# A two-layer decoder on one core: a new order of the steps of all engines, and the first mixture's loops turned into steps

### What is the reference?

```python
x = x + _L0_attn_ref(_layernorm(x), ...)                  # gated recurrence, then a gated MLP of 512
x = x + _L0_xattn_ref(_layernorm(x), ctx, ctx, mask, ...) # 16 heads of 8, rotary, key mask
x = x + _L0_ffn_ref(_layernorm(x), ...)                   # first mixture
x = x + _L1_attn_ref(_layernorm(x), ...)                  # sparse attention: 24 queries chosen per head
x = x + _L1_xattn_ref(ctx, ctx, _layernorm(x), mask, ...) # 16 heads of 8, full mask
x = x + _L1_ffn_ref(_layernorm(x), ...)                   # second mixture: one of 8 experts, hidden 512

def _L0_ffn_ref(x, ...):
    shared = down(silu(gate(x)) * up(x))                  # hidden 256
    scores, indices = top_k(sigmoid(x @ router_w.T + routing_bias), 2)
    w = scores / sum(scores)
    combined = sum over the 2 chosen of 8 experts of w * down_e(silu(gate_e(x)) * up_e(x))
    return shared + combined
```

### Which lines change?

The steps of `WOVEN` and `LATE` stand in a new order on all engines; `FRONT` is unchanged. The loops of the first half's 23 tiles (PE, ACT, DVE) become steps: DVE's first three weight copies (`gc.0` before) are now `tc.0` to `tc.2` in `WOVEN`, and the rest opens `LATE`. POOL's scatters, which stood as `fa.0` and `fb.0` (four sequences each, two scatters a sequence) and in a loop, become `sc.0` to `sc.15` in `WOVEN`; the building of the sparse attention's masks, which stood between the tables on POOL, becomes `ow.0`, `ow.1` (in `WOVEN`) and `ow.2` (in `LATE`). SP's loop of transfers for the first attention is unrolled. A few waits name the steps that the order guaranteed before.

```diff
-                with sp.Fori(0, NSTEP // 3) as i:
-                    for p in range(3):
-                        load_stack(a, i * 3 + (p + 2), (p + 2) % 3)
-                        store_m(a, i * 3 + (p + 1), (p + 1) % 3)
+                for n in range(2, NSTEP):
+                    load_stack(a, n, n % 3)
+                    store_m(a, n - 1, (n - 1) % 3)
...
+            def owns(part):
+
+                chain.settle()
+                if part == 0:
+                    g.wait_ge(w_loaded[3], W_LOADS[3])
+                    link(g.tensor_scalar(negthr[:, :], thr[:, :], -1.0, None, ALU.mult))
+                    g.memset(own_q, 0.0)
+                    link(g.memset(own_o, 1.0))
+                own_qh = own_q.rearrange("p (h u) -> p h u", h=H)
+                for d in range(part * DH // 2, (part + 1) * DH // 2) if part < 2 else []:
+                    link(g.affine_select(out=own_qh, in_=own_qh, compare_op=ALU.not_equal, fill=SCALE, base=-H * d,
+                                         pattern=[[-1, H], [0, NTOP]], channel_multiplier=1))
...
+                g.sem_inc(owns_ready, 1)
+
+            def token_rows(b):
 
                 g.wait_ge(zero0_stored, 32)
-                g.wait_ge(dve_front, after("ps.0"))
-                for b in range(part * HB // 2, (part + 1) * HB // 2):
-                    scatter(b, 0)
+                g.wait_ge(dve_front, after("ps.%d" % (b // HB)))
+                scatter(b, b // HB)
...
             attention(0)
-            pe.wait_ge(act_front, after("nt.3"))
-            slots_in(0)
-            for x in range(NT0):
-                gate_up(x)
-                k, q = group_of(x)
-                if q == 0:
-                    slots_in(k + 1)
-                if x >= 2:
-                    expert_down(x - 2)
             attention(2)
...
 WOVEN = {
     "PE": """
...
-            o1.6 sg.0 X0.7 V2.7 V3.7 cu.0 su.0 o0.7 tr.2 sg.1 X1.7 ro.2 o1.7 po.3 su.1 bk.3 so.0 so.1 sg.2
-            su.2 tr.3 ro.3 so.2 sg.3 su.3 cu.1 so.3
...
+            bk.2 V2.6 o0.6 B0.7 B1.7 V3.6 B2.7 X1.6 V0.7 B3.7 V1.7 o1.6 X0.7 su.0 cu.0 sg.0 tr.2 V2.7 V3.7 ro.2
+            X1.7 o0.7 o1.7 sg.1 po.3 bk.3 su.1 so.0 sg.2 so.1 tr.3 su.2 sg.3 ro.3 su.3 cu.1 so.2 so.3
...
     "DVE": """
...
-            x4.7 x5.7 x6.7 x7.7 P0.7 lg.1 E0.7 N0.6 ta.0 tb.0 N1.6 ad.2 sa.2 sb.2 N0.7 nr.2 cc.0 ps.0 te.0
-            N1.7 hd.0 gc.0 lg.2 hd.1 ad.3 sa.3 sb.3 sd.0 sd.1 nr.3 hd.2 lg.3 sd.2 ta.1 tb.1 hd.3 cc.1 ps.1
-            te.1 sd.3 wt.0
...
+            P0.7 E0.7 N0.6 ad.2 ta.0 sa.2 sb.2 N1.6 tb.0 N0.7 nr.2 cc.0 ps.0 N1.7 hd.0 te.0 ad.3 sa.3 sb.3 hd.1
+            lg.2 nr.3 sd.0 sd.1 hd.2 lg.3 tc.0 tc.1 ta.1 tb.1 wt.0 hd.3 cc.1 ps.1 sd.2 sd.3 tc.2 te.1
...
     "POOL": """
-            c0.0 c1.0 c0.1 c1.1 c0.2 c1.2 c0.3 c1.3 c0.4 rs.0 c1.4 c0.5 c1.5 rs.1 c0.6 c1.6 c0.7 c1.7 rs.2
-            fa.0 rs.3 fb.0
+            c0.0 c1.0 c0.1 c1.1 ow.0 ow.1 c0.2 c1.2 c0.3 c1.3 c0.4 c1.4 rs.0 c0.5 c1.5 rs.1 c0.6 c1.6 c0.7 rs.2
+            c1.7 sc.0 sc.1 sc.2 rs.3 sc.3 sc.4 sc.5 sc.6 sc.7 sc.8 sc.9 sc.10 sc.11 sc.12 sc.13 sc.14 sc.15
...
 LATE = {
     "PE": """
...
+            tk.0 tg.0 tg.1 tg.2 tk.1 td.0 tg.3 tg.4 td.1 tg.5 tg.6 td.2 td.3 tk.2 td.4 td.5 tg.7 tk.3 tg.8 tg.9
+            td.6 td.7 tg.10 tg.11 tk.4 td.8 td.9 td.10 td.11 tg.12 tg.13 tg.14 td.12 td.13 td.14 tg.15 tg.16
+            td.15 tk.5 td.16 tg.17 tg.18 tg.19 tg.20 tg.21 tk.6 td.17 td.18 td.19 td.20 tg.22 tg.23 td.21 td.22
...
```

More of the change, by code:

```diff
@@ L371, in place @@
             return 2 + n if kind == "cnt" else n // 2
-        ORDER = {eng: FRONT[eng] + [s for s in WOVEN[eng] if not of_attention(s) and s[:2] not in ("fa", "fb")]
+        ORDER = {eng: FRONT[eng] + [s for s in WOVEN[eng] if not of_attention(s) and s[:3] not in ("sc.", "ow.", "tc.")]
                  + [s for s in LATE[eng] if s[:-2] in SIGNALS[eng]]
@@ L795, in attention @@
                             copies(int(s[3]), int(s[1]))
-                        elif s in ("fa.0", "fb.0"):
-                            first_rows("ab".index(s[1]))
+                        elif s[:3] == "sc.":
+                            token_rows(int(s[3:]))
+                        elif s[:3] == "ow.":
+                            owns(int(s[3:]))
                         else:
@@ L817, in attention @@
                             scatter_out(int(n))
+                        elif kind == "sc":
+                            token_rows(int(n))
+                        elif kind == "ow":
+                            owns(int(n))
                         else:
@@ L826, in scatter @@
                                          y_tok[:, b, :], None).then_inc(slots_scattered[h], 16)
-            def first_rows(part):
+            def owns(part):
[9 more added lines that the diff above has]
+                                         pattern=[[-1, H], [0, NTOP]], channel_multiplier=1))
+                for c in range(NC) if part == 2 else []:
+                    own_oc = own_o[:, c * D:(c + 1) * D].rearrange("p (h d) -> p h d", h=H)
+                    link(g.affine_select(out=own_oc, in_=own_oc, compare_op=ALU.is_ge, fill=0.0, base=128 * c,
+                                         pattern=[[-NTOP, H], [0, DH]], channel_multiplier=1))
+                    link(g.affine_select(out=own_oc, in_=own_oc, compare_op=ALU.is_ge, fill=0.0, base=NTOP - 1 - 128 * c,
+                                         pattern=[[NTOP, H], [0, DH]], channel_multiplier=-1))
+                g.sem_inc(owns_ready, 1)
+            def token_rows(b):
                 g.wait_ge(zero0_stored, 32)
-                g.wait_ge(dve_front, after("ps.0"))
-                for b in range(part * HB // 2, (part + 1) * HB // 2):
-                    scatter(b, 0)
+                g.wait_ge(dve_front, after("ps.%d" % (b // HB)))
+                scatter(b, b // HB)
             def mixture_step(kind, n):
@@ L875, in front_step @@
                 elif kind == "qsplit":
-                    g.wait_ge(dve_front, after("qrope1.%d" % n))
+                    g.wait_ge(dve_front, after("qrope0.%d" % n, "qrope1.%d" % n))
                     split(g, chain, "qp0", 1, n // 2, True, pool_front)
@@ L887, in _ @@
             attention(0)
[L888 to L908, removed]
             attention(2)
@@ L1153, in group_nT @@
                     act.wait_ge(gu_done, lo2 + n2)
+                else:
+                    act.wait_ge(pe_front, after("su.1", "ro.1"))
                 act.activation(nT[:, k % 2, 0:n * S], T[:, 0:n * S], ACT.Copy).then_inc(slots_nT, 1)
@@ L1563, in own_queries @@
             def own_queries(b):
-                v.wait_ge(owns_ready, 1)
+                v.wait_ge(owns_ready, 3)
                 v.wait_ge(gu_ready, N0)
@@ L1782, in mixture_step @@
                                          ALU.mult))
-                elif kind == "gc":
-                    for x in range(NGU - 1):
-                        gu_copy(x)
                 elif kind == "hd":
@@ L1797, in _ @@
             attention(0)
-            for x in range(NT0):
-                gu_copy(x + NGU - 1)
-                expert_product(x)
             attention(2)
@@ L2136, in slots_in @@
                     pe.wait_ge(slots_nT, k)
+                else:
+                    pe.wait_ge(act_front, after("nt.3"))
                 for j in range(n):
@@ L2421 @@
     "PE": """
[L2422 to L2426, removed]
@@ L2432 @@
-            su.2 tr.3 ro.3 so.2 sg.3 su.3 cu.1 so.3
+            A0.0 A1.0 A2.0 A3.0 A4.0 A5.0 A6.0 A7.0 A0.1 M0.0 A1.1 A2.1 A3.1 A4.1 A5.1 A6.1 A7.1 B0.0 B1.0 B2.0
+            M0.1 V0.0 V1.0 B3.0 A0.2 X0.0 V2.0 V3.0 A1.2 A2.2 o0.0 B0.1 B1.1 A3.2 A4.2 X1.0 V0.1 A5.2 A6.2 V1.1
+            A7.2 o1.0 B2.1 B3.1 A0.3 A1.3 M0.2 X0.1 V2.1 V3.1 o0.1 A2.3 A3.3 A4.3 X1.1 A5.3 B0.2 B1.2 V0.2 A6.3
+            A7.3 o1.1 po.0 V1.2 A0.4 A1.4 B2.2 B3.2 X0.2 A2.4 A3.4 M0.3 o0.2 V2.2 bk.0 A4.4 V3.2 B0.3 B1.3 A5.4
@@ new lines @@
+            A6.4 B2.3 A7.4 X1.2 V0.3 V1.3 o1.2 M0.4 A0.5 V2.3 B3.3 X0.3 A1.5 V3.3 o0.3 A2.5 B0.4 B1.4 A3.5 A4.5
+            X1.3 A5.5 V0.4 V1.4 A6.5 A7.5 o1.3 po.1 B2.4 tr.0 A0.6 A1.6 M0.5 B3.4 A2.6 A3.6 X0.4 V2.4 V3.4 ro.0
+            A4.6 A5.6 bk.1 o0.4 B0.5 A6.6 A7.6 B1.5 B2.5 X1.4 V0.5 V1.5 o1.4 B3.5 A0.7 A1.7 X0.5 V2.5 M0.6 tr.1
+            V3.5 A2.7 A3.7 X1.5 B0.6 o0.5 B1.6 A4.7 A5.7 B2.6 A6.7 ro.1 V0.6 o1.5 A7.7 B3.6 V1.6 M0.7 po.2 X0.6
+            bk.2 V2.6 o0.6 B0.7 B1.7 V3.6 B2.7 X1.6 V0.7 B3.7 V1.7 o1.6 X0.7 su.0 cu.0 sg.0 tr.2 V2.7 V3.7 ro.2
@@ L2439 @@
-            pr.1 sl.3
+            e0.0 e1.0 e2.0 K0.0 e3.0 K1.0 e0.1 s0.0 e1.1 K0.1 s1.0 e2.1 e3.1 K1.1 s0.1 e0.2 e1.2 s1.1 oc.0 K0.2
+            e2.2 e3.2 s0.2 K1.2 e0.3 e1.3 K0.3 s1.2 e2.3 e3.3 s0.3 K1.3 e0.4 e1.4 s1.3 oc.1 K0.4 nt.0 e2.4 e3.4
+            K1.4 s0.4 e0.5 e1.5 e2.5 s1.4 K0.5 e3.5 nt.1 K1.5 e0.6 s0.5 e1.6 s1.5 e2.6 K0.6 oc.2 e3.6 pr.0 e0.7
+            s0.6 K1.6 e1.7 e2.7 K0.7 s1.6 e3.7 nt.2 K1.7 sl.0 s0.7 s1.7 oc.3 sl.1 sl.2 nt.3 pr.1 sl.3
        """.split(),
```

(88 more changed lines are left out.)

77 lines of the change are left out of this document (9 added, 68 removed).

### What does the profiler show before the change?

The page is one execution under the profiler, slowest core; times in us unless marked ns, Lnnn a source line. Parts: engine busy times, 40 slices in busy tenths (PEclk is TensorE's granted clock), DMA queues, the critical chain, the costliest instruction groups (busy, mean ns, idle before and its releaser), DMA issues.

```text
span 669.6 us, 15181 instructions
## 1 busy us (share of the span) xinstructions
PE 574.9 (86%) x4774; PEld 424.8 (63%) x4774; DVE 430.2 (64%) x1183; ACT 314.4 (47%) x743; POOL 255.8 (38%) x399
## 2 busy tenths in 40 slices
...
DMA packets 90477, 77.22 MB, mean 115 GB/s; under 512 B 11528, under 2 KB 83616, under 8 KB 87488
## 3 DMA queue, kind: packets, MB, share of 16 engines
...
...
## 4 chain that ended last, share of the span: by engine, by line
PE 53%; DVE 18%; issue 9%; DMA 7%; POOL 5%; ACT 5%; SPq 2%; DVEq 1%; POOLq 0%; ACTq 0%
PE ps L1832 6%; PE ps L2154 4%; PE ps L2046 4%; PE ps L2033 4%; PE ps L2309 3%; PE ps L2266 3%; PE ps L2291 3%; PE ps L2165 3%; DMA f<-k_scr 2%; PE ps L2262 2%; PE ps L1828 2%; ACT wa L1164 2%; PE ps L2286 2%; PE ps L2106 2%; DMA stack<-x_scr 2%
## 5 line engine op out<-in xcount | busy, mean ns | idle before, releaser
L1627 DVE TENSOR_REDUCE negm<-ps 128x4 f32<-128x512 f32 x128 | 84.4, 688 | 35.0 <-PE ps L2266 29.7
L1164 ACT ACTIVATE wa<-ps 128x1024 f32<-128x1024 f32 x64 | 65.5, 1024 | 60.7 <-PE ps L2291 50.9
L2154 PE MATMUL ps<-nT,f 128*128 128x128 f32 x368 | 50.1, 286 | 1.7 <-DVE wb L1615 0.9
L2154 PEld LDWEIGHTS ps<-nT,f 128*128 128x128 f32 x368 | 46.8, 202 | 2.5 <-DVE wb L1615 1.2
L2309 PE MATMUL ps<-wa,f 128*32 128x128 f32 x1024 | 42.4, 291 | 4.1 <-POOL f L789 2.7
L1094 ACT ACTIVATE wa<-ps,row_sums 128x128 f32<-128x128 f32 x120 | 33.8, 375 | 24.0 <-PE ps L2033 23.9
L825 POOL DMA_INDIRECT x_scr<-y_tok,selT x32 | 31.9, 998 | 25.8 <-ACT stack L1145 11.1
L2046 PE MATMUL ps<-w_w,wa 128*128 x240 | 34.1, 288 | 2.6 <-ACT wa L1094 1.6
L1904 PE MATMUL ps<-identb 128*128 128x512 bf16 x72 | 29.5, 430 | 7.6 <-issue 2.7
L2266 PEld LDWEIGHTS ps<-stack 75*128 75x128 bf16 x352 | 27.6, 98 | 11.9 <-issue 1.5
L2266 PE MATMUL ps<-stack 75*128 75x128 bf16 x352 | 34.6, 221 | 0.0
...
## 6 DMA issues: line engine op xcount, KB each, us to landing
...
```

What stands on the lines that cost most here:

```text
L1164: link.release(act.activation(wa[:, u % 2, :], BF[u % 2], ACT.Exp, scale=SCALE), hWA.filled, hWA.at(stage, n * 4 + u), hB.freed)
L1627: v.tensor_reduce(negm[:, g4 * 4:g4 * 4 + 4, j], A[u % 2].rearrange("p (h k) -> p h k", h=4), AX.X, ALU.max, negate=True).then_inc(hA.free ...
L2154: last = mm(A[x % 2][:, c * S:(c + 1) * S], gu_of[x % NGU][:, c * S:(c + 1) * S], nT[:, k % 2, q * S:(q + 1) * S], start=True, stop=True)
```

### What were the times without the change?

| | |
|---|---|
| time, median of 3 runs | 668.35 us (662.79 to 671.21) |
| profiled execution, span | 669.6 us |
| PE busy | 574.9 us, 86% |
| PE weight load busy | 424.8 us, 63% |
| DVE busy | 430.2 us, 64% |
| ACT busy | 314.4 us, 47% |
| POOL busy | 255.8 us, 38% |
| mean granted clock of PE | 0.935 |
| chain that ended last | PE 53%, DVE 18%, issue 9%, DMA 7%, POOL 5%, ACT 5% |

### Faster or slower?

Slower: a run takes 7.9% more time than it did.

The kernel takes 719.71 us (median of 4 runs, 712.33 to 722.74) against 666.21 us for the kernel before (662.79 to 671.21): a ratio of 1.079 with a 95% interval of 1.0712 to 1.0868. It is slower by about 53 us.

A forecast was written before the change was run, and what follows sets the result against it. TensorE was taken to bound the kernel, busy 574.9 of 669.6 us, with only idle and low-clock stretches to win. Sum: 668.35 - 1 (junction) - 3 (idle time behind it) - 1 (tile loops) = 663 us; range 651 to 673 us.

The forecast's parts named there:

- the price of the order behind the hand-over: Behind the hand-over, from 360 to 660 us: a searched order may win a tenth of TensorE's 31.7 us idle, 3 us.
- 1 us in the tile loops: First mixture's tile loops, where TensorE is busy 19.72 of 20 us: the searched order may win 1 us.
- The hand-over to the first mixture: Junction from attention to the first mixture, through POOL's scatters and the load behind them: 1 us won.
- The first counting matmul: At the hand-over: cu.0 straight behind su.0, attention's last values behind it; should start the positions some 1.1 us sooner.
- The longer wait of POOL at the last block's rstd: Among the scatters: rstd behind six scatters, not eight, so POOL may wait longer; about 2.5 us of scatters now behind it.
- The other side: New gaps lower the clock: 10 us more at half pace and a later rstd give 676 us; slower by over 2%: 0.11.
- building the sparse attention's masks earlier: On POOL, the sparse attention's masks built earlier: claimed to give nothing.

### Why was the prediction wrong?

The prediction said 663 us; the time was 719.7.

- The main cause is the new order itself, not the steps that replaced the loops: with the old order in the new code the kernel took 663.83 us, a ratio of 1.0001 to the kernel before. In the new lists TensorE's next step often needs something that another engine's list has put behind a slow or a waiting step. An engine takes its list in order, so it stands still with ready work behind it: in one place a finished tile stood for 7.2 us behind a waiting copy and a rank.
- The step that failed was the price of the order behind the hand-over: that a searched order wins a tenth of TensorE's idle time there, 3 us, and 1 us in the tile loops, since no work is added. It counted what the order could win, put what it could lose at nothing, and took the busy stretches as safe. But a stretch that is nearly full, like the tile loop with 19.72 of 20 us, has only one way to go. In the first mixture's tiles TensorE was idle for 18.7 us instead of 8.7. Of this, 10.6 us instead of 2.5 stood ahead of the tiles' down products, which the new list puts in runs. For the most part (7.8 us) TensorE's own queue was loading the number of the next tile's expert, which other matmuls had covered before; the rest (2.8 us) was a wait for ACT to empty a bank. With the loop's order put back in the tiles alone these gaps were 3.1 us and the kernel took 712.81 us, 6.9 us less by the medians but with intervals that overlap.
- The largest part lies where the prediction had only a share of 3 us: in the second mixture TensorE waited 20.3 us instead of 0.8 for DVE's tile outs, which empty the bank that the next but one down product writes. With that stage's order put back on all engines the kernel took 691.87 us (27.8 us less); with DVE's list alone 706.97; with DVE's and TensorE's 695.50. So DVE's list alone does not explain it and TensorE's has a part; whether TensorE's alone would have been enough was not tried. DVE put the ranks (3.6 us each), the weight copies that wait for a gelu, and the routing ahead of tile outs that were ready; TensorE had no other work placed under them.
- The hand-over to the first mixture was forecast as 1 us won, and 3.3 us were lost: from the shared expert's start to the first tile it took 42.4 us instead of 39.1. The first counting matmul, which gives the chosen tokens their positions, did come sooner behind that start (3.1 us instead of 4.8). The longer wait of POOL at the last block's rstd, a layer norm step that stands among the scatters and that the forecast named, came too: 3.32 us instead of 1.07, so the scatters ended no sooner. What it missed is TensorE's own list around the second counting matmul, where one of the shared expert's down products went from ahead of it to behind it. The choice of experts that this matmul needs came 8.0 us behind the last router matmul, as before (8.1). TensorE now waited 5.26 us for it instead of 1.79, and then ran down products for 6.21 us instead of 2.80 ahead of the first tile.
- The first cross attention had lost 8 us before that. With the order of the table up to the tiles alone put back, the kernel took 705.81 us, 13.9 us less by the medians and 1.45 points by the ratio. Which steps cost it stays open.
- The other side had been named as "new gaps let the clock fall", for 676 us. The direction and the mechanism are there, but as a consequence: of the 50 us between the profiled spans 13.8 are longer busy time of the same matmuls, in part from the lower clock (0.927 instead of 0.935), and 36 are idle time. Against the profile of the old order in the new code (660.0 us, 564.6 us busy, clock 0.955) it is 24 and 36. The idle time was the term that was missing.
- That building the sparse attention's masks earlier would give nothing was not tested by itself.

By ratios, in points of 6.6 us, the table up to the tiles gives 1.45 points, the tiles 0.46 (not clear of noise) and the second mixture 3.65 of the 7.9. The remaining 2.3 points belong to the sparse and the second cross attention (stages 9 us longer together) and to what the parts do to each other; no run separates these.
